# Attention scores from two 4-byte parts in array halves, rings of 4 and 3 banks, and a reversed last group

**Profile.** The page is one execution under the profiler, slowest core; times in us unless marked ns, Lnnn a source line. Parts: engine busy times, 40 slices in busy tenths (PEclk is TensorE's granted clock), DMA queues, the critical chain, the costliest instruction groups (busy, mean ns, idle before and its releaser), DMA issues.

```text
span 687.5 us, 11115 instructions
## 1 busy us (share of the span) xinstructions
PE 650.8 (95%) x4145; PEld 340.8 (50%) x4145; DVE 483.5 (70%) x884; ACT 384.4 (56%) x513; POOL 119.4 (17%) x196
## 2 busy tenths in 40 slices
PE   1989999999999989999999999999999899999997
PEld 1877443334334324433433333444342588888886
DVE  5777889999899858898998898984431384434343
ACT  3575445464666556665766666577779743333331
POOL 4544142402003101102110102023020200000000
PEclk9999999899999989999999999999999999999999
DMA  6767149100005900000870000400000000000000
GB/s 217 253 194 221 47 55 116 16 1 2 2 2 64 118 4 2 2 2 1 97 89 2 1 1 3 138 1 2 1 2 1 1 0 1 31 1 31 0 31 31
DMA packets 24407, 30.64 MB, mean 45 GB/s; under 512 B 2924, under 2 KB 21776, under 8 KB 24360
## 3 DMA queue, kind: packets, MB, share of 16 engines
q1 hardware_dynamic: 24360, 30.01, 21.2%
HBM read 21.32 MB, written 8.39 MB: 43 GB/s over the span
## 4 chain that ended last, share of the span: by engine, by line
PE 81%; ACT 6%; DVE 5%; DMA 4%; SPq 2%; issue 1%; POOL 0%; DVEq 0%; ACTq 0%
PE psA L1188 17%; PE psS L1155 16%; PE psT L1059 15%; PE psT L1170 15%; ACT PR L772 4%; DMA QA<-mrows 3%; PE psA L1223 3%; PE psS L1223 3%; DVE pmax L883 3%; PE psS L1059 3%; PE psS L1153 2%; PE psT L1110 1%; PE psT L1112 1%; PE psS L1252 1%; PE psA L1059 1%
## 5 line engine op out<-in xcount | busy, mean ns | idle before, releaser
L883 DVE TENSOR_REDUCE pmax<-psS 128x1 f32<-128x512 f32 (+3 forms) x560 | 340.1, 668 | 44.0 <-PE psS L1155 41.7
L772 ACT ACTIVATE PR<-psT 128x1024 f32<-128x1024 f32 (+3 forms) x320 | 271.0, 896 | 151.2 <-PE psT L1170 150.3
L1155 PE MATMUL psS<-KA,QA 96*128 96x512 bf16 (+2 forms) x832 | 184.4, 311 | 2.5 <-DVE pmax L883 1.5
L1170 PE MATMUL psT<-QA,KA 99*128 99x512 bf16 (+3 forms) x640 | 164.5, 352 | 8.1 <-DMA QA<-mrows 4.3
L1188 PE MATMUL psA<-PR,VG 128*32 128x512 f32 (+3 forms) x1280 | 149.8, 542 | 0.1
L1155 PEld LDWEIGHTS psS<-KA,QA 96*128 96x128 bf16 x832 | 65.6, 98 | 128.5 <-DVE pmax L883 84.1
L1170 PEld LDWEIGHTS psT<-QA,KA 99*128 99x128 bf16 x640 | 56.2, 99 | 81.9 <-ACT PR L772 30.4
L642 POOL TENSOR_SCALAR_AFFINE_SELECT PR<-PR 128x512 f32<-128x512 f32 x64 | 41.0, 640 | 200.3 <-ACT PR L772 198.3
L986 DVE SCALAR_TENSOR_TENSOR hf<-psT,cols,sg 128x512 f32<-128x512 f32 x32 | 24.0, 749 | 50.6 <-ACT sg L741 50.6
L741 ACT ACTIVATE sg<-psT,cols 128x512 f32<-128x512 f32 x32 | 22.0, 687 | 53.8 <-PE psT L1059 53.8
L1059 PE MATMUL psT<-X2h,UGh 128*128 (+1 forms) x128 | 50.5, 395 | 1.2 <-DVE UGl L977 1.2
(11 more groups left out here) (136 smaller groups left out, 675.4 us busy)
## 6 DMA issues: line engine op xcount, KB each, us to landing
scr<-parts SPq DMA_DIRECT2D x16, 384.0 KB, 3.1
QA<-scr SPq DMA_DIRECT2D x18, 256.0 KB, 13.6
KA<-scr SPq DMA_DIRECT2D x18, 256.0 KB, 15.7
xin<-L_attn_X SPq DMA_DIRECT2D x4, 512.0 KB, 5.8
X<-L_attn_X SPq DMA_DIRECT2D x1, 2048.0 KB, 7.9
out<-yst SPq DMA_DIRECT2D x4, 512.0 KB, 2.8
QA<-scr SPq DMA_DIRECT2D x24, 64.0 KB, 2.9
KA<-scr SPq DMA_DIRECT2D x24, 64.0 KB, 2.9
```

The lines of the kernel that those rows point to most:

```text
L772: nc.scalar.activation(PR[:, u % PRING, h:h + EH, off:BW], psT[:, slot:slot + EH, off:BW], ACT.Exp, scale=float(DH) ** -0.5).then_inc(t_re ...
L883: nc.vector.tensor_reduce(pmax[:, (i // TPB) % 2, i % TPB, heads[0]:heads[-1] + 1, slot], psS[:, S_BANK[S_NO[s]], 0:len(heads) * width] .r ...
L1155: last = nc.tensor.matmul(bank[:, m * width:(m + 1) * width], QA[0:ROWS, g % 2, h, i * P:(i + 1) * P], KA[0:ROWS, g % 2, h, k0:k0 + width] ...
L1170: last = nc.tensor.matmul(psT[:, T_NO[s] % TRING * EH + m, off:BW], KA[0:ROWS + MROWS, g % 2, h + m, j * P:(j + 1) * P], QA[0:ROWS + MROWS ...
```

**Timings so far.**

| | us |
|---|---|
| median of 3 runs | 688.39 (687.89 to 691.55) |
| profiled execution, its span | 687.5 |
| PE busy | 650.8 (95%) |
| DVE busy | 483.5 (70%) |
| ACT busy | 384.4 (56%) |
| PE in the stretch 300 to 350 us | 50.00 of 50 |
| DVE in the same stretch | 45.03 of 50 |
| ACT in the same stretch | 32.08 of 50 |

**Computes.**

```python
x = x + attn(layernorm(x))       # attn norms again, with ln_g and ln_b
x = x + ffn(layernorm(x))
# attn: Q, K, V = split_heads(Xn @ W + b); scores = Q K^T / sqrt(16), causal
#       A = softmax(scores); out = (A V) @ Wo + bo
# ffn:  x = fwht(x * SU_ug) / 64; up, gate = x @ W_up.T, x @ W_gate.T (each scaled)
#       x = silu(gate) * up; x = fwht(x * SU_dp) / 64; out = x @ W_down.T * scale
```

**Change tried.** Queries and keys are kept as two parts rounded to fp32r (4 bytes) instead of three bf16 parts: three products instead of six, 48 rows instead of 96, and two rows for the maximum instead of three, so 50 rows instead of 99. Even heads lie in partitions 0 to 63 and odd heads in 64 to 127 of QA and KA. A step of the maxima takes heads of one half only and one bank; the causal mask is added by two matmuls of 64 rows. A step of the exponentials is one head and one bank (it was two heads and two banks), so ScalarE has 640 exponentials instead of 320. psS is a ring of 4 banks, psT a ring of 3. The third part of Q and K, with its GpSimd subtraction and one ScalarE copy for each projection round, is gone. The planner has other durations, a time for each half of the array, and the first feed-forward block in its list in place of `TAIL`. The last head group takes its query blocks in the order 3, 2, 1, 0, and the feed-forward blocks follow that order. The loops of blocks 1 to 3 are unrolled in the source.

```diff
-Q_SLOTS = (0, 0, 0, 1, 1, 2)
-K_SLOTS = (0, 1, 2, 0, 1, 0)
+HALF = P // 2
+PAIRS = HG // 2
+Q_SLOTS = (0, 0, 1)
+K_SLOTS = (0, 1, 0)
-MROWS = 3
+MROWS = 2
-EH = 2
-SRING = 3
-TRING = 4 // EH
+SRING = 4
+TRING = 3
+TURNS = [(g, b) for g in range(GROUPS) for b in (range(BLOCKS) if g < GROUPS - 1 else reversed(range(BLOCKS)))]
...
-    jobs = [("diag", (0, 1, 2, 3), i * P, P, 0)]
-    per = BW // (rem * P) if rem else 0
-    for h in range(0, HG, per) if rem else ():
-        jobs.append(("part", tuple(range(h, h + per)), full * BW, rem * P, 1))
+    width = (rem + 1) * P
+    per = min(PAIRS, BW // width)
+    jobs = [(tuple(range(2 * p + m, 2 * (p + per) + m, 2)), full * BW, width, 0, True)
+            for p in range(0, PAIRS, per) for m in range(2)]
...
-        QA, _ = put("QA", [P, 2, HG, SEQ], bf16, a_ops)
+        QA, _ = put("QA", [P, 2, PAIRS, SEQ], f32r, a_ops)
...
-                if kind == "diag":
-                    nc.tensor.matmul(bank, identb[:, :], mask[:, :, :], start=True, stop=False)
+                at = slice(m * HALF, m * HALF + ROWS)
+                for n, h in enumerate(heads):
+                    last = nc.tensor.matmul(bank[:, n * width:(n + 1) * width],
+                                            QA[at, g % 2, h // 2, i * P:(i + 1) * P],
+                                            KA[at, g % 2, h // 2, k0:k0 + width],
+                                            start=(n == 0), stop=(not diag and n == len(heads) - 1))
...
-                for m in range(EH):
-                    last = nc.tensor.matmul(
-                        psT[:, T_NO[s] % TRING * EH + m, off:BW],
-                        KA[0:ROWS + MROWS, g % 2, h + m, j * P:(j + 1) * P],
-                        QA[0:ROWS + MROWS, g % 2, h + m, b * BW + off:(b + 1) * BW],
-                        start=True, stop=True)
-                last.then_inc(t_filled, 1)
+                at = slice(h % 2 * HALF, h % 2 * HALF + ROWS + MROWS)
+                nc.tensor.matmul(psT[:, T_NO[s] % TRING, off:BW],
+                                 KA[at, g % 2, h // 2, j * P:(j + 1) * P],
+                                 QA[at, g % 2, h // 2, b * BW + off:(b + 1) * BW],
+                                 start=True, stop=True).then_inc(t_filled, 1)
...
-                nc.gpsimd.tensor_tensor(out=parts[:, r % PARTS, 2, :], in0=part_rest[:, r % RESTS, :],
-                                        in1=parts[:, r % PARTS, 1, :], op=ALU.subtract).then_inc(parts_ready, 1)
```

More of the change, by code:

```diff
@@ L55 @@
 NCOLS = 36
-EH = 2
-SRING = 3
-TRING = 4 // EH
-PARTS, RESTS = 6, 4
+SRING = 4
+TRING = 3
+PARTS = 6
 PREP_ROUNDS = 24
+TURNS = [(g, b) for g in range(GROUPS) for b in (range(BLOCKS) if g < GROUPS - 1 else reversed(range(BLOCKS)))]
+TURN_NO = {s: n for n, s in enumerate(TURNS)}
+FFN_BLOCKS = [b for g, b in TURNS if g == GROUPS - 1]
+LAST = FFN_BLOCKS[-1]
 def max_jobs(i):
     full, rem = divmod(i, TPB)
-    jobs = [("diag", (0, 1, 2, 3), i * P, P, 0)]
-    per = BW // (rem * P) if rem else 0
-    for h in range(0, HG, per) if rem else ():
-        jobs.append(("part", tuple(range(h, h + per)), full * BW, rem * P, 1))
+    width = (rem + 1) * P
+    per = min(PAIRS, BW // width)
+    jobs = [(tuple(range(2 * p + m, 2 * (p + per) + m, 2)), full * BW, width, 0, True)
+            for p in range(0, PAIRS, per) for m in range(2)]
     for f in range(full):
         for h in range(HG):
-            jobs.append(("part", (h,), f * BW, BW, 2 + f))
+            jobs.append(((h,), f * BW, BW, 1 + f, False))
     return jobs
-UNITS = sum(TPB * (b + 1) for b in range(BLOCKS))
-def unit_no(g, b, j):
-    return g * UNITS + sum(TPB * (x + 1) for x in range(b)) + j
+UNIT_LIST = [(g, b, j) for g, b in TURNS for j in range(TPB * (b + 1))]
+UNIT_NO = {u: n for n, u in enumerate(UNIT_LIST)}
+GROUP_UNITS = len(UNIT_LIST) // GROUPS
 def is_diag(b, j):
     return j >= TPB * b
+DIAG_NO = {u: n for n, u in enumerate(u for u in UNIT_LIST if is_diag(*u[1:]))}
 def plan():
-    TO_READER, TO_PE, ROWS_DMA = 0.18, 0.10, 4.0
-    t = dve = act = 0.0
+    SEEN, BACK, ROWS_DMA = 0.19, 0.09, 3.6
+    SHAPE = 0.09
+    t = dve = act = pool = 0.0
+    half = [0.0, 0.0]
     steps = []
     maxq = []
-    for g in range(GROUPS):
-        for i in range(TILES):
+    for g, b in TURNS:
+        for i in range(b * TPB, (b + 1) * TPB):
             maxq += [("max", g, i, k) for k in range(len(max_jobs(i)))]
[L109 to L113, removed]
+        maxq.append(("rowmax", g, b))
+    expq = [u + (h,) for u in UNIT_LIST for h in range(HG)]
+    avq = list(UNIT_LIST)
     prepq = list(range(PREP_ROUNDS))
@@ L117, in plan @@
     ops_at = {0: 0.0, 1: 30.0}
-    psA_free, chain_block = 0.0, 0
+    psA_free = 0.0
+    chain = list(FFN_BLOCKS)
+    ffnq = [("wsplit", 0), ("wsplit", 1), ("ug", 0), ("wsplit", 2), ("wsplit", "down"), ("ug", 1), ("wsplit", 3),
+            ("ug", 2), ("wsplit", 4), ("down", 0), ("ug", 3), ("wsplit", 5), ("down", 1), ("wsplit", 6), ("ug", 4),
+            ("down", 2), ("wsplit", 7), ("ug", 5), ("down", 3), ("ug", 6), ("down", 4), ("ug", 7), ("down", 5)]
+    ws_at, h_at, hs_at = {}, {-2: 0.0, -1: 0.0}, {}
@@ L120, in s_free, with whole, read_s @@
+    cut = None
     def s_free():
-        return s_read[-SRING] if len(s_read) >= SRING else 0.0
+        ring = SRING if cut is None else SRING // 2
+        return s_read[-ring] if len(s_read) >= ring else 0.0
     def t_free():
         return t_read[-TRING] if len(t_read) >= TRING else 0.0
-    while maxq or expq or avq or later or prepq:
-        cand = []
+    def whole(at, us):
+        start = max(at, *half)
+        half[0] = half[1] = start + us
+        return start + us
+    def read_s(at, us, more=0.09):
+        start = max(dve, at + SEEN)
+        s_read.append(start + us + more + BACK)
+        return start + us
@@ new lines, in read_t @@
+    def read_t(at, us):
+        start = max(act, at + SEEN)
+        t_read.append(start + us + 0.1 + BACK)
+        return start + us
+    while maxq or expq or avq or later or prepq or ffnq:
+        cand = []
+        if not (maxq or expq or avq or prepq):
+            if cut is None:
+                cut = len(steps)
+            while ffnq and ffnq[0][0] == "wsplit":
+                steps.append(ffnq.pop(0))
+                split = 0.62 if steps[-1][1] != "down" else 1.9
+                act = max(act, t) + split
+                dve = max(dve, act + 0.2) + split + 0.1
+                ws_at[steps[-1][1]] = dve + BACK
+            if ffnq:
+                what, k = ffnq[0]
+                r = max(ws_at[k], h_at[k - 2]) if what == "ug" else max(hs_at[k], ws_at["down"])
+                if what != "ug" or k or chain[0:1] != FFN_BLOCKS[0:1]:
+                    cand.append((max(r, *half), 1, "ffn", 0))
@@ L128, in plan @@
         for n, (r, st) in enumerate(later):
-            if st[0] == "oT" and st[1] != chain_block:
+            if st[0] == "oT" and st[1] != chain[0]:
                 continue
-            cand.append((r if st[0] == "xh2" else max(r, s_free()), 0, "later", n))
+            cand.append((max(r if st[0] == "xh2" else max(r, s_free()), *half), 0, "later", n))
         if maxq and maxq[0][1] in ops_at:
-            cand.append((max(s_free(), ops_at[maxq[0][1]]), 1, "max", 0))
+            m = max_jobs(maxq[0][2])[maxq[0][3]][0][0] % 2
@@ L142, in plan @@
+            before = UNIT_LIST[u - PRING] if u >= PRING else None
+            if (g, b) in rows_at and (before is None or before in av_at) and not (g == GROUPS - 1 and prepq):
+                cand.append((max(t_free(), rows_at[g, b], half[h % 2]), 1.5, "exp", 0))
         if prepq:
             if prepq[0] < 16 or expq[0] > (0, 3, 0, 0):
-                cand.append((t_free(), 4, "prep", 0))
-        now = [c for c in cand if c[0] <= t]
+                cand.append((max(t_free(), *half), 4, "prep", 0))
@@ L146, in plan @@
+        now = [c for c in cand if c[0] <= t + 0.03]
         r, _, kind, n = min(now, key=lambda c: c[1]) if now else min(cand)
@@ L163, in plan @@
             w = BW - max(j - TPB * b, 0) * P
-            t += EH * w / 2400
+            half[h % 2] = t + w / 2400 + 0.016
+            t += 0.004
             steps.append(("exp", g, b, j, h))
[L166 to L169, removed]
+            ready = av_at[UNIT_LIST[UNIT_NO[g, b, j] - PRING]] if UNIT_NO[g, b, j] >= PRING else 0.0
+            act = read_t(max(half[h % 2], ready), w / 1200 + 0.067)
+            if h == HG - 1:
+                exp_at[g, b, j] = act + 0.1 + BACK
+                if is_diag(b, j):
+                    pool = max(pool, act + 0.2) + 0.7
+                    exp_at[g, b, j] = pool + 0.1
         elif kind == "av":
@@ L172, in plan @@
             w = BW - max(j - TPB * b, 0) * P
-            t += 4 * w / 2400 + 0.08
+            t = whole(t, 4 * w / 2400 + 0.016 + 2 * SHAPE)
             steps.append(("av", g, b, j))
-            av_at[unit_no(g, b, j)] = t + 0.1
+            av_at[g, b, j] = t
```

(119 more changed lines are left out.)

223 lines of the change are left out of this document (110 added, 113 removed).

**Outcome.** Change in run time: +6.2%.

The changed kernel took 735.3 us (median of 4, 729.2 to 740.9) against 689.5 before (687.9 to 691.6): a ratio of 1.062, 95% interval 1.055 to 1.069. It is slower by 45 us. The profiled execution took 732.1 us, with a span of 730.4.

The account below looks back on a forecast made before the run. The prediction took TensorE to set attention's pace, VectorE close behind and limiting after the change. From 688.4 us it took 35 (maxima), 50 (end of attention) and 2 (start): 601, plus 7 for collisions: 608 us, range 580 to 655.

Parts of the forecast that it names:

- a start 2 us shorter: Start of the kernel: the shorter split of Q and K gives maxima 2 us earlier.
- 7 us allowed for collisions: Whole kernel: 7 us added for collisions between the two rings, since TensorE and VectorE become nearly equal limits.
- The halves overlap fully, and eight score matmuls take 0.9 us: Middle of attention: two score matmuls run in the array's halves; eight take 0.9 us instead of about 1.8, cycle about 2.1.
- The forecast's rival: Attention: 4-byte weight loads serialise, score matmuls keep 1.8 us per cycle, shape changes add 32 us: about 700; slower had 0.06.
- The stage of the maxima shrinks by 35 us: Stage of the maxima: at most VectorE's 44 us of idle time can go; 35 taken, as fixed order leaves some waits.
- VectorE become the limit: Middle of attention: VectorE's four reductions, 0.61 us each, set a cycle of 2.45 us instead of 2.84.
- The reversed group leaves the smallest block, and the end falls to 25 us: Last maximum to feed-forward start: the smallest block is left over, so 76 us fall to about 25, 50 gained.
- ScalarE's exponentials keep pace with the maxima: Attention: ScalarE's 271.0 us, even with some 15 more for 320 more instructions, can keep pace with VectorE if TensorE does.
- The feed-forward part is unchanged: From 539.7 us to the end: the 148 us stay unchanged.

**Why the prediction was wrong.**

The forecast was 608 us, by a stage of the maxima 35 us shorter, an end of attention 50 us shorter and a start 2 us shorter, with 7 us allowed for collisions. Measured were 735 us against 690. The main cause of the loss is the end of attention, between the last row maximum and the first feed-forward split: it was to fall from 76 to 25 us and grew from 75.9 to 116.5. Of the 640 exponentials (one head and one bank each) 150 were still to come there, and TensorE ran at half clock for 44 us in a row.

Two further changes take back most of the 45 us. With the last head group in forward order the kernel took 709.3 us, 26 less; with 38 zero matmuls in TensorE's gaps in that end it took 720.1 us, 15 less. They overlap, since the end of attention has less half clock in forward order; with both the kernel took 705.2 us, 30 less. With zero matmuls in it the end takes 100.1 us in reversed order and 101.1 in forward order. So the losses shown by runs are two: some 16 us of half clock in the end, and 9 to 12 us that the reversal costs in the feed-forward part. With both, 13 us remain in the medians, and 18 between the profiled executions: there the end is still 25 us longer than before, at a clock of 0.98, and the start and the stage of the maxima are 7 us shorter. No run takes that remainder of the end away without a loss elsewhere.

**"The halves overlap fully, and eight score matmuls take 0.9 us": the overlap was right, its size not.** In the timeline of the changed kernel, between two products with V, three score matmuls of the maxima and two of the exponentials run side by side:

```profile
303.54 0.72 PE L1175 MATMUL psS<-KA,QA 48*128 48x512 f32 x3
...
303.88 0.62 PE L1198 MATMUL psT<-QA,KA 50*128 50x512 f32 x2
304.15 0.49 PE L1175 MATMUL psS<-KA,QA 48*128 48x512 f32 x1
304.33 0.39 PE L1198 MATMUL psT<-QA,KA 50*128 50x512 f32 x1
...
304.65 1.07 PE L1214 MATMUL psA<-PR,VG 128*32 128x512 f32 x8
```

Seven of them take 304.65 - 303.54 = 1.11 us, 0.16 each; before, eight took about 1.8 us, 0.23 each. Eight would take 1.27 us, not 0.9. The Trainium skill, "TensorE: Matmul & The Clock Gate", Part 3, says that matmuls in different row groups of the array run concurrently; the trace agrees, but not by a factor of two in this mix. The forecast's rival had the halves not overlapping, because the weight loads serialise, and 0.2 us more around each product with V: about 700 us. It named the right side and the wrong reason. The 0.2 us is an estimate that no run shows: from a product with V to the next score matmul it is 306.72 - 305.72 = 1.00 us before and 304.65 to 305.64, 0.99 us, after. Whether the 4-byte loads keep the overlap from being full wasn't tested.

**"The stage of the maxima shrinks by 35 us": 3.8 measured.** At full clock a gain was there: 154 reductions in 102 us (255 to 357 us, 1.51 per us) against 298 in 213 us before (250 to 463 us, 1.40 per us), which is some 20 us over the stage, an estimate. VectorE's reductions in these two windows and in one at half clock (first before, then after; busy time, reductions, clock):

```profile
250.00:463.00 213.00, 180.44 (x298) 1.00 0.17 27
```

```profile
255.00:357.00 102.00, 90.13 (x154) 1.00 0.26 33
357.50:371.00 13.50, 7.85 (x13) 0.50 0.01 2
```

But the clock was at half for 51 us of this stage instead of 14, and in 13.5 us of that (357.5 to 371) only 13 reductions were done, 0.96 per us. At 1.51 - 0.96 per us, 37 us more of half clock cost 37 x 0.55 / 1.51 = 13 us, an estimate. Holding the clock up there with extra matmuls didn't pay: with fills in all of attention the mean clock was 0.976 and the time 751.1 us. The forecast had VectorE become the limit, so that most of its 44.0 us of waits would go; it waited 43.7 us.

**"The reversed group leaves the smallest block, and the end falls to 25 us": wrong, and the largest error.** The forecast took for granted that ScalarE's exponentials keep pace with the maxima. They didn't: when the last maximum was done, 150 of the 640 exponentials were still to come, nearly a whole head group (160), and with it the largest block, which the reversal had put first. The list gives maxima precedence, and the ring of 3 single banks holds ScalarE to 2.06 of 2.60 us. With one bank moved from the maxima to the exponentials 47 were left and the end was 34.9 us, but the maxima took 68 us longer than in the changed kernel. The 40.6 us by which the end grew can be split like this: 16 for the clock, measured with the zero matmuls; 16 for 26 exponentials more at the pace of before, 26 x 75.9 / 124, an estimate; and 8 that remain, in which the longer cycle lies (2.60 us at full clock instead of 2.09).

**What a relieved TensorE does to its own clock: a term that the forecast had at nothing.** A TensorE that does its work sooner waits more. Before, in this end, it had a cycle of 2.09 us that was nearly full. After, it waited in each cycle of 2.60 us, 0.45 us for a bank, and at 466.6 us the granted clock fell from 2.4 to 1.2 GHz and stayed there for 44 us, with the cycle at 4.06. Two zero matmuls in each cycle kept it at full. By the Trainium skill, "TensorE: Matmul & The Clock Gate", Part 1, the throttled state is the default and activity releases it. The trace and the run agree: the clock of that stretch is 0.50 with the gaps and 1.00 with the gaps filled.

**"The feed-forward part is unchanged": 9.8 us more.** With the forward order it took 148.6 us, so this is the reversal. By the order of the steps, the two smallest blocks end attention right behind one another, and their output steps fall into the first feed-forward block. The timeline of the changed kernel there:

```profile
615.23 1.09 PE L1223 MATMUL psS<-identf,xh 128*128 128x128 f32 x8 [3.02 <-DVE xh L981]
...
617.90 0.80 PE L1076 MATMUL psT<-X2h,UGh 128*128 128x512 f32 x1 [1.57 <-DVE X2l L946]
```

TensorE waits 3.02 and then 1.57 us for VectorE, and runs 6.9 us at half clock (616.7 to 623.6 us), where a matmul of 0.39 us takes 0.63. That is 4.6 us of waits and, at half speed, some 3 us more, an estimate: 8 of the 9.8.

**What to carry to other kernels.**

Before you count a faster engine as gained time, ask what it does with the time: if it only waits more often, TensorE's clock may fall, and the stretch can get slower than it was. Filling the gaps helped where TensorE was waiting (116.5 to 100.1 us) and cost 31 us where its queue was the limit. Price a reordering by what is left over when the limiting engine finishes, counted from the list of steps, and not by the size of the last block. A bank moved from one ring to another in a full PSUM shortened one stretch by 82 us and lengthened the other by 68: look at both.

**What the runs showed of the hardware.**

The clock fell behind a stretch (456.3 to 466.6 us, TensorE busy 8.92 of 10.30) where no single wait of TensorE's matmuls was over 0.45 us: short gaps in each cycle of 2.60 us were enough. Matmuls with zero weights in these gaps kept it up (clock 1.00 from 460.6 to 560.7 us). At half clock one product with V took 1.94 us instead of 1.06 and the cycle 4.06 instead of 2.60, so that ScalarE's idle time grew from 0.54 to 1.99 us in each. Two heads in the two halves of the array took 0.16 us for each score matmul of 512 columns, against 0.23 in the full array. And the time at half clock differs between executions of one program: one with spans of 708.6 and 693.1 us had mean clocks of 0.946 and 0.969.
